# A gated graph layer: ScalarE and VectorE do four steps of a tile's end at other places of the next tile's order

### What does this kernel compute?

```python
agg = adj @ x
msg = relu(agg @ W_msg.T + b_msg)
i_r, i_z, i_n = split(msg @ W_ih.T + b_ih, 3)
h_r, h_z, h_n = split(x @ W_hh.T + b_hh, 3)
r = sigmoid(i_r + h_r); z = sigmoid(i_z + h_z)
n = tanh(i_n + r * h_n)
out = layernorm(x + (1 - z) * n + z * x)      # over the 128 columns, eps 1e-5
```

### What does the change do?

Three things move; no instruction is added or removed. ScalarE's copy of the tile's sum and its `half_hn` step go from piece 2 to piece 3 (behind the transposition wait, the DMA issue and the rounding of piece 3). VectorE's row statistics go from the end of piece 14 to the end of piece 15, and GpSimd's `rstd` and `shift` from piece 13 to piece 14. ScalarE's four normalising instructions go from the end of piece 15 to pieces 0 and 1 of the next tile, two behind the rounding and the copy of each.

```diff
--- before.py
+++ after.py
@@ -401,16 +401,17 @@
                     ve.wait_ge(state_scaled, u + 1)
                     ve.wait_ge(cand_scaled, u + 1)
                     nc.vector.tensor_tensor(mixed, ps_h[:, :], mixed, ALU.subtract).then_inc(total_done, 1)
-                if s == 14:
-
-                    ve.wait_ge(sum_turned, u + 1)
-                    for h in range(QUADS):
-                        nc.vector.bn_stats(stats[:, h, :], ps_m[:, h * D:(h + 1) * D]).then_inc(stats_done, 1)
-                    ve.wait_ge(stats_done, QUADS * (u + 1))
-
-                    nc.vector.tensor_copy(waited[:, :], zero[:, 0:1])
-                    for h in range(QUADS):
-                        nc.vector.bn_aggr(moments[:, h, :], stats[:, h, :]).then_inc(moments_done, 1)
+
+            def statistics(u):
+
+                ve.wait_ge(sum_turned, u + 1)
+                for h in range(QUADS):
+                    nc.vector.bn_stats(stats[:, h, :], ps_m[:, h * D:(h + 1) * D]).then_inc(stats_done, 1)
+                ve.wait_ge(stats_done, QUADS * (u + 1))
+
+                nc.vector.tensor_copy(waited[:, :], zero[:, 0:1])
+                for h in range(QUADS):
+                    nc.vector.bn_aggr(moments[:, h, :], stats[:, h, :]).then_inc(moments_done, 1)
 
             def last_gru():
 
@@ -492,6 +493,7 @@
                     lows(t, s, False)
                     gru(t - 1, s)
                     early(t, s)
+                statistics(t - 1)
             for s in range(PIECES - LAG, PIECES):
                 for b in vector_blocks(s):
                     subtract_low(TILES - 1, s, b, False)
@@ -573,7 +575,7 @@
                     nc.scalar.activation(state_high[:, :], ps_h[:, :], ACT.Copy).then_inc(state_high_done, 1)
 
             def gru(u, s, odd):
-                if s == 2:
+                if s == 3:
                     copy_agg(u, odd)
                     act.wait_ge(hn_mm, u + 1)
                     if not isinstance(u, int) or u:
@@ -598,12 +600,14 @@
                     act.wait_ge(cand_in, u + 1)
                     nc.scalar.activation(ps_n[:, :], mixed, ACT.Tanh,
                                          bias=bias[:, B_IN:B_IN + 1]).then_inc(cand_done, 1)
-                if s == 15:
-
+
+            def norm(u, s):
+
+                if s == 0:
                     act.wait_ge(shift_done, u + 1)
-                    for h in range(QUADS):
-                        nc.scalar.activation(y[:, h, :], ps_m[:, h * D:(h + 1) * D], ACT.Identity,
-                                             bias=shift[:, h:h + 1], scale=rstd[:, h:h + 1]).then_inc(normed, 1)
+                for h in range(HALVES * s, HALVES * (s + 1)):
+                    nc.scalar.activation(y[:, h, :], ps_m[:, h * D:(h + 1) * D], ACT.Identity,
+                                         bias=shift[:, h:h + 1], scale=rstd[:, h:h + 1]).then_inc(normed, 1)
 
             def last_gru():
                 act.wait_ge(piece_used, PIECES * TILES)
@@ -665,21 +669,30 @@
                 early(0, s)
                 if s == PIECES - 1:
                     act.wait_ge(bias_done, 3)
+            for s in range(HALVES):
+                round_high(1, s, False)
+                copy_highs(1, s, False)
             with act.Fori(1, TILES - 2, 2) as pair:
                 for odd in (1, 0):
                     t = pair + 1 - odd
-                    for s in range(PIECES):
+                    for s in range(HALVES, PIECES):
                         next_chunk(t, s, False)
                         round_high(t, s, False)
                         copy_highs(t, s, False)
                         gru(t - 1, s, 1 - odd)
                         early(t, s)
-            for s in range(PIECES):
+                    for s in range(HALVES):
+                        round_high(t + 1, s, False)
+                        copy_highs(t + 1, s, False)
+                        norm(t - 1, s)
+            for s in range(HALVES, PIECES):
                 next_chunk(TILES - 1, s, True)
                 round_high(TILES - 1, s, False)
                 copy_highs(TILES - 1, s, False)
                 gru(TILES - 2, s, 0)
                 early(TILES - 1, s)
+            for s in range(HALVES):
+                norm(TILES - 2, s)
             last_gru()
 
 
@@ -711,7 +724,7 @@
                                         ALU.subtract).then_inc(x_low_done_pool, 1)
 
             def gru(u, s):
-                if s == 13:
+                if s == 14:
                     pool.wait_ge(moments_done, QUADS * (u + 1))
                     nc.gpsimd.tensor_tensor(var_eps[:, :], moments[:, :, 1], four_eps[:, :],
                                             ALU.add).then_inc(var_done, 1)
```

### Where does the old version spend its time?

How to read it: one execution, slowest core, us unless ns; L and a number is a source line. 1 busy time by engine, 2 the same in 40 slices (tenths; PEclk the granted TensorE clock), 3 DMA queues, 4 the chain that set the end, 5 groups by cost and what they waited for, 6 DMA issues and landing times.

```text
span 898.8 us, 12427 instructions
## 1 busy us (share of the span) xinstructions
PE 861.6 (96%) x3372; PEld 624.9 (70%) x3372; DVE 784.6 (87%) x738; ACT 612.3 (68%) x647; POOL 785.2 (87%) x330
## 2 busy tenths in 40 slices
PE   4789999999999999999999999999999999999995
PEld 2457676777777777777777776777777777777774
DVE  4698798989989889898989989898998989899883
ACT  1366767777777777677767766777777677777772
POOL 3579889899999989999998999899899989989992
PEclk9999999999999999999999999999999999999998
DMA  9999999899999999999999999999999899999920
GB/s 259 353 353 341 303 316 342 298 335 318 330 330 355 330 300 342 329 318 335 333 342 314 326 337 300 338 351 340 319 334 320 296 349 335 337 315 338 330 72 24
DMA packets 151742, 281.68 MB, mean 313 GB/s; under 512 B 5032, under 2 KB 18735, under 8 KB 151727
## 3 DMA queue, kind: packets, MB, share of 16 engines
q1 hardware_dynamic: 78454, 144.98, 49.9%
q10 hardware_dynamic: 73272, 136.52, 45.5%
HBM read 277.29 MB, written 4.19 MB: 313 GB/s over the span
## 4 chain that ended last, share of the span: by engine, by line
PE 77%; DVE 7%; DMA 5%; issue 4%; ACT 3%; POOL 2%; ACTq 2%; DVEq 0%; POOLq 0%
PE ps_even L781 9%; PE ps_even L782 9%; PE ps_even L793 9%; PE ps_odd L781 9%; PE ps_odd L793 9%; PE ps_odd L782 8%; PE ps_even L776 8%; PE ps_odd L776 7%; DVE turned L348 4%; DMA raw<-in_adj 4%; ACT high L545 2%; POOL low L699 2%; DMA raw<-in_x 1%; DVE low L356 1%; PE ps_m L833 1%
## 5 line engine op out<-in xcount | busy, mean ns | idle before, releaser
L699 POOL TENSOR_TENSOR low<-turned,high 128x1024 fp32r<-128x1024 f32 (+1 forms) x256 | 753.9, 2964 | 81.6 <-ACT high L545 28.1
L348 DVE STREAM_TRANSPOSE turned<-raw 128x2048 f32<-128x2048 f32 x256 | 581.5, 2290 | 81.4 <-DMA raw<-in_adj 78.8
L545 ACT ACTIVATE high<-turned 128x1536 fp32r<-128x1536 f32 (+1 forms) x256 | 407.8, 1593 | 167.0 <-POOL low L699 73.1
L781 PE MATMUL ps_even<-high,x_low 128*128 128x512 f32 x384 | 192.1, 500 | 4.7 <-ACT high L545 4.7
L781 PE MATMUL ps_odd<-high,x_low 128*128 128x512 f32 x384 | 192.3, 501 | 3.1 <-ACT high L545 3.1
L555 ACT ACTIVATE ps_high<-high 128x512 f32<-128x512 f32 x192 | 115.7, 602 | 82.9 <-DVE low L356 75.9
L782 PE MATMUL ps_even<-high,x_high 128*128 128x512 f32 x384 | 151.2, 394 | 0.0
L782 PE MATMUL ps_odd<-high,x_high 128*128 128x512 f32 x384 | 151.0, 393 | 0.0
L356 DVE TENSOR_TENSOR low<-turned,ps_high 128x512 fp32r<-128x512 f32 x192 | 124.7, 649 | 1.8 <-ACT ps_high L555 1.8
L793 PE MATMUL ps_odd<-low,x_high 128*128 128x512 f32 x384 | 109.2, 393 | 1.2 <-POOL low L699 1.2
L793 PE MATMUL ps_even<-low,x_high 128*128 128x512 f32 x384 | 109.3, 392 | 0.1
(11 more groups left out here) (145 smaller groups left out, 603.4 us busy)
## 6 DMA issues: line engine op xcount, KB each, us to landing
raw<-in_adj SPq DMA_DIRECT2D x126, 1024.0 KB, 12.5
raw<-in_adj ACTq DMA_DIRECT2D x126, 1024.0 KB, 13.4
rows<-in_x SPq DMA_DIRECT2D x16, 256.0 KB, 11.0
out<-work SPq DMA_DIRECT2D x15, 256.0 KB, 9.3
raw<-in_x ACTq DMA_DIRECT2D x8, 256.0 KB, 10.0
raw<-in_x SPq DMA_DIRECT2D x8, 256.0 KB, 9.2
raw<-in_adj ACTq DMA_DIRECT2D x4, 512.0 KB, 13.8
raw<-in_adj SPq DMA_DIRECT2D x4, 512.0 KB, 13.3
```

The source lines that it names most:

```text
L348: nc.vector.transpose(dst, src).then_inc(piece_turned, 1)
L545: nc.scalar.activation(highs[s % HALVES][:, 0:n * ROWS], turned[:, s % RING, 0:n, :].rearrange("p b r -> p (b r)"), ACT.Copy).then_inc(hig ...
L699: nc.gpsimd.tensor_tensor(lows_of[s % HALVES][:, 0:n], turned[:, s % RING, :, :].rearrange("p b r -> p (b r)")[:, 0:n], highs[s % HALVES][ ...
L781: nc.tensor.matmul(ps[:, :], x_block(x_low, x_low_last, s, b), rhs, start=False, stop=False)
```

### How fast was the old version?

| engine | busy us | share of the span |
|---|---|---|
| TensorE (PE) | 861.6 | 96% |
| GpSimd (POOL) | 785.2 | 87% |
| VectorE (DVE) | 784.6 | 87% |
| ScalarE (ACT) | 612.3 | 68% |

### What happened to the run time?

The kernel now needs 2.3% more time.

The changed kernel takes 920.18 us (median of 5 runs, 919.68 to 921.81), against 899.21 us of the kernel before beside it: a ratio of 1.0231, with a 95% interval of 1.0209 to 1.0253. It is 21 us slower. The profiled execution took 919.68 us, with a span of 917.9 us and a granted clock of 0.994, as before.

A forecast was written before the change was run, and what follows sets the result against it. TensorE was taken to bound the kernel for most of the span. A third of 0.86 us over 15 tiles, 4.5 us, with nothing counted for the normalisation, gave 895.2 us, with 890 to 900.5 as the range.

The forecast's parts named there:

- TensorE bounds the kernel, and about 11 us is the most that reordering gives: Windows from 60 to 840 us: 46 matmuls missing at 0.25 us each, 11.4 us, taken as the most reordering can give.
- The normalisation moves out from ahead of the first rounding, and counts for nothing: ScalarE's 1.49 us normalisation leaves the front of the next tile's first rounding; TensorE rarely waited there, so no gain counted.
- The statistics behind transposition 15 let it start 1.27 us sooner, and the loads go out sooner too: 4.5 us: End of each tile: weight load's 1.10 us wait shrinks to 0.24; a third of 0.86 us over 15 tiles, 4.5 us.
- The copy of the sum behind the rounding of piece 3 has a margin of 0.2 us, and at worst costs 0.7 us a tile: 906 us: Copy comes behind high(3), ending near 573.2 us against TensorE's arrival at 573.4; at worst 0.7 us in 15 tiles.
- the rival: GpSimd often holds high(3), so the message product waits for the sum's copy: about 906 us; chance of slower 0.14.

### Why was the prediction wrong?

The forecast was 895.2 us, with 890 to 900.5; measured were 920.18 us. The main cause of the loss is the place of SP's store of the finished tile. SP works in order, the store waits for ScalarE's normalisation, and it stands ahead of SP's two loads of the third chunk. With the normalisation at pieces 0 and 1 of the next tile the store goes out less than 1 us ahead of those loads instead of some 6 us, and in four of 13 tiles it holds them back, 0.39 to 1.05 us behind ScalarE's half of the same chunk. With only the store set behind the loads in the changed kernel it took 903.96 us, 16.2 us less; with only the normalisation moved, in the kernel before, it took 912.43 us. The rest came from the later copy of the sum, which costs only beside the later store.

- **TensorE bounds the kernel, and about 11 us is the most that reordering gives.** The bound on the gain could stand, but it hid that the kernel was close to a second limit. One of the two raw slots runs a closed loop: third chunk loaded (15.56 us from the issue until its first transposition starts), four pieces transposed, the next tile's first chunk loaded, four pieces transposed. With the waits between them these steps make up the tile's 52.64 us. With the normalisation moved alone the third chunk was ready after 16.58 us, 1.02 more, and the tile took 53.53 us, 0.89 more. VectorE's 78.8 us of waits for the load were in the profile and weren't put into the sum. That the DMA engines are full was used for the first three windows only, but their share is 0.98 to 1.01 in all the later ones too.
- **The normalisation moves out from ahead of the first rounding, and counts for nothing.** This is the step that failed. It asks what the move frees on ScalarE, and not who waits for the result. SP's store does (its wait rose from 88.7 to 197.0 us), and behind the store stand the loads. In three of the 14 tiles of the changed kernel looked at, transposition 3, which frees the slot, was even done ahead of the normalisation, and SP's loads went out 1.04 to 1.21 us behind that transposition, in a fourth 0.55 us; in the other ten they left 0.16 us behind it, as before. Counted from transposition 3, the four late tiles started on the third chunk 13.0 us later together than before, and nine others 3.2 us.
- **The statistics behind transposition 15 let it start 1.27 us sooner, and the loads go out sooner too: 4.5 us.** The chain holds in the trace: transposition 15 ended at 556.93 us, ScalarE's two load issues ran from 557.09 to 558.02, and the rounding began at 558.22, though its row names TensorE as what ended the wait. The sooner start came as well: the time between the issues for the first and the second chunk of a tile fell from 13.85 to 12.54 us. It was given back: from that issue to the third chunk's it rose from 11.84 to 13.41 us. With the store behind the loads and the copy at piece 2, which leaves statistics and normalisation moved, the kernel took 901.39 us, a ratio of 1.0014 (0.9992 to 1.0036), which leaves no room for 4.5 us of gain. With the DMA engines' share at 0.96 to 1.02 in every stretch before, a likely reason, not tested by itself, is that an earlier issue brings no earlier end.
- **The copy of the sum behind the rounding of piece 3 has a margin of 0.2 us, and at worst costs 0.7 us a tile: 906 us.** The wait came, 13.0 us in 15 times, up to 2.01 us. It doesn't cost by itself: moved alone in the kernel before, the kernel took 898.53 us, with one wait of 1.8 us. In the changed kernel, the copy put back alone gives 12.6 us (907.54 us), about as much as the waits, but not by them: with it put back, no tile has SP's loads more than 0.3 us later than before, and the third chunk is ready after 15.79 us instead of 16.55. With the store already behind the loads the copy gives only 2.6 us (903.96 to 901.39), and the ranges of these two overlap (902.62 to 906.94 and 897.86 to 904.97). As far as these runs show, the late copy costs mainly by way of the store, which it makes late in four tiles. So the rival was rightly named, but its price was laid on TensorE's wait alone. How exactly the copy's wait reaches the next normalisation was not traced step by step.

Why a late issue costs more than its delay can be read from the packets. With the store held back until the slot is free, in the kernel before, SP's loads went out 0.7 us behind ScalarE's in every tile, and the kernel took 938.51 us, where 908 to 914 had been expected. SP's half then ended 3.7 us behind ScalarE's, where before it ended 1.0 us ahead, and with only SP's half under way 216 GB/s moved, against 360 GB/s with both. Left open is what the normalisation moved alone costs by: there SP's loads went out on time in every tile, the store's bytes landed 3.39 us behind their issue against 2.95 before, and the third chunk was still 1.02 us later.

### What carries over to other kernels?

When a step is moved later, follow its semaphore, not only its engine: a store that waits for it holds every load behind it in the same in-order queue, and a load split over two queues then ends with its later half. Issue the loads that a closed buffer loop needs ahead of a store that nobody soon waits for. A kernel can show TensorE at 96% and still stand within 1 us a tile of its load loop, and a part that costs nothing alone (898.53 us) can cost 12.6 us beside another.

### What did the runs show of the hardware?

A 256 KB store issued less than 1 us ahead of 2 MB of loads from the same queue goes with later landings in both queues' halves: with only the normalisation moved, SP's landed after 12.12 us and ScalarE's after 12.80 us, against 11.26 and 12.07, as the profile gives landings out, in the order of issue. The Trainium skill, page "DMA: Bandwidth & Descriptors", section "Queues, rings and completion order", has SP and ScalarE each owning one ring on each of the same 16 DMA engines, with ring order inside a ring. These landings agree: ScalarE's half, which has no store in its queue, is later too, and the store issued 6 us earlier landed only 9.50 us behind its issue, behind the second chunk's loads, against 4.19 us.

An issue that is less than 1 us late is paid back several times. With the store held back until the slot was free, SP's loads went out about 0.7 us behind ScalarE's, and the last packet of SP's half was 3.7 us behind that of ScalarE's; before, with both issued together, it was 1.0 us ahead. VectorE has to wait for the later half. I hadn't expected that 256 KB and 0.7 us would shift the two halves by 4.7 us against each other.

A busy share near 1 of the DMA engines does not mean the full rate. In one chunk of that same kernel the two queues' shares add up to over 100% in both stretches looked at, but with both halves under way 360 GB/s moved, and with SP's half alone 216 GB/s. Whether the missing queue or the missing half of the buffer makes the difference, no run here shows.
